# Splitting the projection weights of a graph-attention kernel over two load queues

**Profiler page.** One profiled execution on the slowest core, in us unless ns is written; L12 is line 12 of the kernel. 1 busy time (PEld: TensorE's weight loads), 2 busy tenths in 40 slices (PEclk: granted clock), 3 DMA queues, 4 the chain that ended last, 5 costly groups with the idle time before them and its releaser, 6 DMA issues.

```text
span 214.6 us, 3658 instructions; the slowest of 8 cores (212.2 to 214.6 us)
## 1 busy us (share of the span) xinstructions
PE 204.3 (95%) x1505; PEld 188.9 (88%) x1505; DVE 162.2 (76%) x300; ACT 70.3 (33%) x143; POOL 7.8 (4%) x17
## 2 busy tenths in 40 slices
PE   8698799999999999999999999999999999999990
PEld 8696799999999999999999999999777888886760
DVE  2527983999999999999996757574722599995374
ACT  2324343400400404400400400011658988844231
POOL 0420000000000000000000000002210000000000
PEclk9969999999999999999999999999999999999998
DMA  6999019520110202002000000000000000000002
GB/s 155 300 307 328 29 32 310 216 92 8 50 50 0 98 3 95 6 11 87 5 0 3 0 0 3 0 0 3 0 0 3 0 0 0 0 5 0 0 0 98
DMA packets 3120, 12.32 MB, mean 57 GB/s; under 512 B 352, under 2 KB 672, under 8 KB 2464
## 3 DMA queue, kind: packets, MB, share of 16 engines
q1 hardware_dynamic: 2880, 11.80, 17.0%
q10 hardware_dynamic: 224, 0.30, 0.4%
HBM read 11.53 MB, written 0.56 MB: 56 GB/s over the span
## 4 chain that ended last, share of the span: by engine, by line
PE 91%; DMA 3%; DVE 3%; issue 1%; ACT 1%; SPq 0%; DVEq 0%
PE banks L440 53%; PE banks L489 11%; PE banks L543 6%; PE banks L525 5%; PE banks L371 5%; DMA fc_t<-in_fc_t 3%; PE banks L513 2%; PE banks L459 2%; PE banks L362 1%; PE banks L383 1%; PE banks L464 1%; DVE ring L1013 1%; PE banks L342 1%; PE banks L358 1%; DVE ring L833 1%
## 5 line engine op out<-in xcount | busy, mean ns | idle before, releaser
L440 PE MATMUL banks<-values,ring 128*128 128x129 f32 x1024 | 116.3, 275 | 1.9 <-DVE ring L833 1.9
L440 PEld LDWEIGHTS banks<-values,ring 128*128 128x128 f32 x1024 | 115.2, 192 | 2.3 <-ACT values L610 2.1
L833 DVE SCALAR_TENSOR_TENSOR ring<-r_row,p_col,adj_t 128x1024 f32<-128x1024 f32 (+2 forms) x80 | 81.0, 1065 | 13.2 <-PE banks L440 8.9
L576 ACT ACTIVATE values<-v_col 128x8 f32<-128x8 f32 x8 | 1.7, 218 | 61.8 <-PE banks L371 61.2
L856 DVE SCALAR_TENSOR_TENSOR y<-banks,rden,y 128x128 f32<-128x128 f32 x64 | 17.5, 343 | 0.3
L610 ACT ACTIVATE values<-banks,v_col 128x128 f32<-128x128 f32 x64 | 17.3, 381 | 0.0
L489 PE MATMUL banks<-conv_hi 128*128 128x512 f32 x34 | 13.8, 406 | 0.0
L371 PE MATMUL banks<-w_all,h_t 128*128 128x128 f32 x112 | 13.6, 275 | 0.0
L489 PE MATMUL banks<-conv_hi,conv_lo 128*128 128x512 f32 x34 | 13.4, 395 | 0.0
L371 PEld LDWEIGHTS banks<-w_all,h_t 128*128 128x128 f32 x112 | 13.1, 192 | 0.1
L489 PE MATMUL banks<-conv_lo,conv_hi 128*128 128x512 f32 x30 | 11.8, 395 | 0.0
(11 more groups left out here) (151 smaller groups left out, 193.9 us busy)
## 6 DMA issues: line engine op xcount, KB each, us to landing
adj_t<-in_adj_t SPq DMA_DIRECT2D x4, 1024.0 KB, 14.9
r_row<-r_rows SPq DMA_DIRECT2D x7, 512.0 KB, 3.9
layer<-in_raw SPq DMA_DIRECT2D x1, 1472.0 KB, 11.3
fc_t<-in_fc_t SPq DMA_DIRECT2D x1, 512.0 KB, 7.1
fp<-in_fp SPq DMA_DIRECT2D x1, 512.0 KB, 8.1
out_t<-ring SPq DMA_DIRECT2D x2, 256.0 KB, 2.0
late<-in_late SPq DMA_DIRECT2D x1, 368.0 KB, 11.7
x_in<-in_x SPq DMA_DIRECT2D x1, 256.0 KB, 3.4
```

The costliest lines, as they stand in the source:

```text
L440: last = pe.matmul(o_block(j, i), block(scores, first + i), values[h % 2][:, t, :], start=(t == 0 and i % 3 == 0), stop=(t == T - 1), skip ...
L576: return act.activation(dst, src, ACT.Copy)
L833: dve.scalar_tensor_tensor(out=ring[:, tile_slot(j, t), cols], in0=r_row[h % R_ROWS][:, cols], scalar=p_col[:, t, h:h + 1], in1=adj_t[:, t ...
```

**Starting point.**

| what | value |
|---|---|
| time, median of 3 runs | 218.1 us (217.62 to 218.35) |
| profiled execution: its own time, span of the slowest core | 216.39 us, 214.6 us |
| spans of the eight cores | 212.2 to 214.6 us |
| PE busy, DVE busy, ACT busy | 95%, 76%, 33% of the span |
| TensorE idle before line 383, waiting for fc_t | 1.73 us |
| warm-up matmuls end | 7.14 us |
| first and second half of h0 written by ScalarE | 8.09 us, 9.44 us |
| first attention matmul (line 440) | 22.66 us |
| second half of x: its first reader on VectorE starts | 5.38 us |

**Reference program.**

```python
h = maximum(layernorm(x), 0)                  # x: 1024 nodes x 128, for each graph
feat_proj = (h @ fc_w + fc_b)                 # 8 heads of 128
q, k = feat_proj @ q_w + q_b, feat_proj @ k_w + k_b
attn = softmax(leaky_relu(q + k.T + (1 - adj) * -1e9, 0.01))
x = x + sigmoid((attn @ feat_proj as 1024 x 1024) @ fp_w + fp_b + h)
h = maximum(layernorm(x), 0)
x = x + L1_gnn(h, adj)                        # conv1, conv2, exp(-dist) messages, GRU gates
```

**Modification.** fc_t is loaded in two halves of four heads, the first on the sync queue right behind the first half of x, the second on ScalarE's queue behind the second half of x. The short columns move from the sync queue to the head of ScalarE's queue. TensorE waits for the first half of fc_t before head 0 and for the second before head 4. Nothing else changes.

```diff
-        fc_loaded, fp_loaded = sem("fc_loaded"), sem("fp_loaded")
+        fc_loaded, fp_loaded = [sem(f"fc_loaded{i}") for i in range(2)], sem("fp_loaded")
...
+        def load_fc(eng, part):
+            heads = slice(part * H // 2, (part + 1) * H // 2)
+            eng.dma_start(fc_t[:, heads, :], fc_t_in[:, heads.start * D:heads.stop * D]).then_inc(fc_loaded[part], 16)
+
         @blk.sync
         def _(sp):
             load_x(sp, 0)
-            sp.dma_start(vecs[:, 0:VEC_FIRST], vecs_in[:, 0:VEC_FIRST]).then_inc(vecs_loaded[0], 16)
-            sp.dma_start(fc_t.rearrange("p h i -> p (h i)"), fc_t_in).then_inc(fc_loaded, 16)
+            load_fc(sp, 0)
             sp.dma_start(fp.rearrange("p h d -> p (h d)"), fp_in).then_inc(fp_loaded, 16)
...
             pe.wait_ge(vecs_loaded[0], 16)
-            pe.wait_ge(fc_loaded, 16)
             for h in range(H):
+                if h % (H // 2) == 0:
+                    pe.wait_ge(fc_loaded[h // (H // 2)], 16)
                 last = pe.matmul(kq_cols[:, h, :], fc_t[:, h, :], vec("kq_w"), start=True, stop=True)
...
+            act.dma_start(vecs[:, 0:VEC_FIRST], vecs_in[:, 0:VEC_FIRST]).then_inc(vecs_loaded[0], 16)
             load_x(act, 1)
+            load_fc(act, 1)
```

**Estimate beforehand.** The prediction took one opening chain through TensorE, idle until fc_t landed, to set the end. A gain of 1.2 us plus part of the clock dip's 1.4 us made about 1.6 us: 216.5 us, range 214.9 to 218.1.

**Outcome.** Run time went up by 0.51%.

The change made the kernel slower: 218.69 us (median) against 217.80 us before, ratio 1.0051 (95% interval 1.003 to 1.0072). The slowest core of the profiled execution has a span of 216.6 us, and of 214.6 us before.

The account below looks back on a forecast made before the run.

Parts of the forecast that it names:

- fc_t complete by 6 to 7 us: Opening loads: 512 KB of x, 80 KB of columns, 512 KB of fc_t at 290 GB/s; 1.73 us of waiting should go.
- products starting at 7.15 us: Opening on TensorE: fc_t products follow the warm-up from 7.15 us, reaching the value weights at about 9.7 us.
- The wait for fp at 10.2 us: First value weights: TensorE waits for fp until 10.2 us, starting them then and not at 11.4 us; gain 1.2 us.
- The clock: Dip from 12 to 16 us, over the scores: even chance to vanish on the slowest core; its work 1.4 us shorter.
- The side sentence, slower at 219 us: Opening: second half of x over 1 us late delays second half of h0, clock dips longer: 219 us; slower 0.07.

**Why the prediction was wrong.**

The prediction was 216.5 us, a gain of 1.6 us; the kernel took 218.69 us, a loss of 0.9 us by the medians.

**Main cause.** The second half of fc_t, alone on ScalarE's queue behind the columns and half of x, landed at 9.95 us on the mean core, where all of fc_t had landed at 8.0 us. Meanwhile the sync queue was already moving fp, which is needed later and landed at 9.5 us. With fp and what follows it held back until that half had landed, it came at 7.8 us, on the latest core at 8.8 us, where the earliest core of the change had 9.0 us. With that half put back on the sync queue, fc_t was complete at 8.1 us and the time could not be told from that of the kernel before (ratio 1.0002, interval 0.9965 to 1.0039). The 80 KB of columns ahead of it have their part too: with them back on the sync queue the second half landed at 7.6 us although fp was not held, but then the first half came last, at 8.5 us.

**The step that failed: fc_t complete by 6 to 7 us.** It divided the 1104 KB needed first (x, columns, fc_t) by 290 GB/s, as if the engines moved the needed loads first whichever queue they stand on. They did not: the half on the sync queue came at 6.6 us, the other 3.3 us later. Nor was there such a landing to be had. Before the change the same 1104 KB stood ahead of the last product, and they were in at 8.0 us on the mean core and at 8.7 us on the slowest; with fp held back they still took until 7.8 us. The same sum, done for the kernel before, would have given 6 to 7 us there too, against a trace that showed 8.7 us. The other end of the step, products starting at 7.15 us where the warm-up ended, did not hold either: on the core that was slowest after the change the first half of fc_t was in at 6.9 us, but the warm-up ran to about 8.0 us and the first products started at 7.84 us. Splitting the loads added no bandwidth either: from 2 to 10 us the cores moved 265 GB/s on the mean before and 263 GB/s after. The Trainium skill says the same ("DMA: Bandwidth & Descriptors", section "Rules for kernel authors"): spreading transfers over issuing engines does not help bandwidth, as they run on the same 16 DMA engines and interleave. The trace agrees.

**The wait for fp at 10.2 us.** The forecast had TensorE wait for fp and gain 1.2 us, with fp no earlier than before. It came 0.2 us earlier (9.5 against 9.7 us on the mean core), and no longer mattered, since fc_t came after it.

**The clock.** The dip in TensorE's clock ahead of the attention was given an even chance to vanish, because the idle gap would close. The gap moved between the products of heads 3 and 4 instead, and in the profiled executions the mean core spent 5.2 us of the first 25 us at half speed against 2.1 us. That idle time of TensorE in the opening does this, two runs show from both sides. With four products that feed nothing put into the gap of the changed kernel, 1.6 us were left, and 3 of 10 runs had a core with a mean clock under 0.984, where 16 of 18 had one; the mean of the runs fell from 218.55 to 217.73 us, although fc_t still landed at 9.7 us. With six of the eighteen warm-up products taken out of the kernel before, it took 219.47 us, ratio 1.0079 (in the one traced execution fc_t was also 0.7 us later). How long the gap is does not tell how long the dip lasts. After the change the four cores with the longer dip (mean clock 0.86 in the first 25 us) waited 0.9 to 1.3 us for the second half of fc_t, the four others (0.93) 1.2 to 2.4 us. One core of each kind, 3 and then 4, in the last eight products of fc_t; core 3 already takes longer for them:

```profile
9.65 1.51 PE L387 MATMUL banks<-vecs,fc_t 128*128 128x2 f32 x8 [0.90 <-DMA fc_t<-in_fc_t]
9.87 1.05 PE L387 MATMUL banks<-vecs,fc_t 128*128 128x2 f32 x8 [2.36 <-DMA fc_t<-in_fc_t]
```

What decides this on a single core stays open. The Trainium skill describes the pattern ("TensorE: Matmul & The Clock Gate", section "HAM oscillation — how this bites in real kernels"): a matmul kernel whose TensorE falls to half speed after waits for loads. Here the granted clock of the slowest core was 0.54 from 10 to 12 us and 0.50 from 12 to 16 us, behind such a wait.

**The shares of the two.** On the slowest profiled cores attention starts 2.03 us later. At full clock the last eight products take 1.05 us, as on core 4 above, and not 1.86 us; they would end at 11.18 us against 10.79 us, so the landing is worth 0.4 us there. The rest is the clock: 0.8 us in these products, 1.0 us in the transposes, bias and value weights up to the scores (0.95 + 0.23 + 1.05 against 0.50 + 0.12 + 0.59 us), less 0.2 us in the scores. The first two of these terms before the change:

```profile
10.79 0.50 PE banks L342 x4
11.28 0.12 PE banks L347 x2
```

Over all runs the split is more even; the profiled execution before the change was one of the shorter runs (216.39 us). Call a run long when at least one core has a mean clock under 0.984. Of the kernel before, 15 of 25 runs were long and averaged 218.07 us, the others 216.53 us; after the change 16 of 18 were long, at 218.72 us, the other two at 217.25 us. Like against like the change costs 0.65 to 0.7 us, and the greater number of long runs adds about 0.45 us (0.29 of the runs times 1.5 us). That makes the 1.1 us between the two means. It is an estimate: the two sets of runs are of different batches, and in a third batch 17 runs of the kernel before averaged 218.33 us (12 long) and 216.90 us, 0.3 to 0.4 us more, which would leave half of the 0.7 us. In the batch of the 25 runs the kernel with the gap filled had 3 of 10 long runs, at 218.80 us, the others at 217.27 us, both 0.7 us above the kernel before: the greater number of long runs was gone, the cost like against like stayed.

**The side sentence, slower at 219 us.** It had the second half of x come late behind the columns and the clock dip longer. Its time was close, and the longer dip came true, but that the time was close is luck: the second half of x did come 2.0 us later (7.0 against 5.0 us), but it was hidden behind fc_t, which the sentence had in time. With fc_t back on the sync queue and x as late, the time was no longer than before. There the products of fc_t ended 0.6 us earlier than before the change, and the chain of all eight cores ran through the late x and the normalisation, which took this back.

**What stays open.** By what rule the queues share. With fp in two transfers, each with the same 2 KB rows as a half of fc_t, the second half of fc_t still landed at 10.1 us. With the columns back on the sync queue the time could not be told from the kernel before or from the change (ratio 1.0026, 0.9991 to 1.0061), although fc_t was complete at 8.5 us.

**What to carry to other kernels.**

A load that is needed first should not be split onto a second queue while the first queue goes straight on to loads that are needed later: here both ran at once, and the later half paid. Count what moves beside each load, not only what stands ahead of it, and take the later of the two landings. Before a landing is forecast by bytes over a rate, do the same sum for the kernel at hand: here it would have missed the landing that its trace shows by about 2 us. A wait on a load just ahead of a short chain of TensorE work cost twice here, once as the wait and again through the lower clock after it; a few products that feed nothing took most of the second part away.

**What was not expected of the hardware.**

- A small difference in what stands ahead on two queues moved the landings by far more than its bytes. The halves of fc_t are 256 KB each and were issued 0.5 us apart, the first behind 256 KB, the second behind 336 KB, and they landed 3.3 us apart on the mean core (6.6 and 9.95 us). With the 80 KB of columns moved over to the first queue the order turned round: 8.5 and 7.6 us.
- A shorter kernel ran longer: taking six warm-up products away cost 0.8%, and adding four in a wait brought the mean of the runs from 218.55 to 217.73 us.
- Times of one kernel fall into two groups 1.5 us apart (216.53 and 218.07 us on average before the change), by whether one core of the eight has a mean clock under 0.984. The slowest core sets the time, so one such core in eight is enough, and a change can move the time by how often this happens.
